# Time mix: inverse roots of the norms by logarithm and exponential on ScalarE

**Profiler page.** The page is one execution under the profiler, slowest core; times in us unless marked ns, Lnnn a source line. Parts: engine busy times, 40 slices in busy tenths (PEclk is TensorE's granted clock), DMA queues, the critical chain, the costliest instruction groups (busy, mean ns, idle before and its releaser), DMA issues. The chain is left out here.

```text
span 4930.4 us, 53834 instructions
## 1 busy us (share of the span) xinstructions
PE 3985.6 (81%) x16610; PEld 1794.6 (36%) x16610; DVE 3336.2 (68%) x4187; ACT 1511.0 (31%) x2168; POOL 1754.0 (36%) x1151
## 2 busy tenths in 40 slices
PE   6998989689977778776765998988986777777668
PEld 2333333267732222221542333333332222222236
DVE  4767676343248888887655777676773888888854
ACT  1323332321112222221312545454452222222232
POOL 1655665510024545453530000000000554545544
PEclk8999999899989999998887999999998998999879
DMA  3111111100020000001033231313201000000000
GB/s 125 50 36 62 34 50 37 69 13 0 1 77 23 16 15 15 15 23 52 17 118 56 54 77 40 74 29 82 50 12 70 23 15 19 19 15 15 15 35 26
DMA packets 73979, 193.96 MB, mean 39 GB/s; under 512 B 11888, under 2 KB 34160, under 8 KB 67440
## 3 DMA queue, kind: packets, MB, share of 16 engines
q1 hardware_dynamic: 69680, 165.57, 12.1%
q0 software_dynamic: 4032, 25.17, 1.5%
HBM read 147.05 MB, written 42.99 MB: 39 GB/s over the span
## 5 line engine op out<-in xcount | busy, mean ns | idle before, releaser
L2356 DVE TENSOR_REDUCE gq_mx<-gq_dve_bank 128x1 f32<-128x512 f32 x1024 | 658.6, 686 | 137.2 <-PE gq_dve_bank L2136 103.1
L2531 ACT ACTIVATE gq_probs<-gq_score 128x1024 f32<-128x1024 f32 x512 | 506.6, 1023 | 507.2 <-PE gq_score L2154 504.7
L1530 POOL TENSOR_TENSOR at_total<-at_total,at_probs 128x1024 f32<-128x1024 f32 x192 | 449.6, 2375 | 68.6 <-ACT at_probs L1490 68.6
L663 POOL TENSOR_TENSOR L1tm_states<-L1tm_states,L1tm_r 128x512 f32<-128x512 f32 x256 | 332.2, 1300 | 324.4 <-DVE L1tm_states L397 323.4
L663 POOL TENSOR_TENSOR L3tm_states<-L3tm_states,L3tm_r 128x512 f32<-128x512 f32 x256 | 332.2, 1300 | 324.3 <-DVE L3tm_states L397 323.2
L1490 ACT ACTIVATE at_probs<-at_score 128x1024 f32<-128x1024 f32 x256 | 250.8, 1022 | 589.6 <-PE at_score L1202 539.3
L2136 PE MATMUL gq_dve_bank<-gq_k_st,gq_q_st 48*128 48x512 f32 x1024 | 258.0, 500 | 125.9 <-DVE gq_mx L2356 98.2
L1371 DVE TENSOR_REDUCE at_mx<-at_dve_bank 128x1 f32<-128x512 f32 x512 | 316.2, 682 | 46.9 <-PE at_dve_bank L1185 44.9
L397 DVE TENSOR_TENSOR_SCAN L3tm_states<-L3tm_w,L3tm_states,L3tm_kv_bank 128x512 f32<-128x512 f32 x256 | 324.9, 1269 | 4.0 <-ACT L3tm_w L568 3.9
L397 DVE TENSOR_TENSOR_SCAN L1tm_states<-L1tm_w,L1tm_states,L1tm_kv_bank 128x512 f32<-128x512 f32 x256 | 324.8, 1269 | 4.0 <-ACT L1tm_w L568 3.9
L2040 POOL CAST gq_q_hi<-gq_qf 128x512 fp32r<-128x512 f32 x16 | 9.8, 610 | 820.1 <-DVEq L2343 820.1
(11 more groups left out here) (402 smaller groups left out, 7933.0 us busy)
## 6 DMA issues: line engine op xcount, KB each, us to landing
at_k_st<-k_parts SPq DMA_DIRECT2D x48, 256.0 KB, 4.5
gq_q_st<-q_parts SPq DMA_DIRECT2D x96, 128.0 KB, 4.3
at_ctxT<-context SPq DMA_DIRECT2D x4, 2048.0 KB, 7.4
k_parts<-at_k_part SPq DMA_DIRECT2D x16, 512.0 KB, 2.6
L1tm_v_st<-v_parts SPq DMA_DIRECT2D x16, 512.0 KB, 3.4
L1cm_mask_b<-L_mask SPq DMA_DIRECT2D x4, 2048.0 KB, 7.2
gq_ctxT<-context POOLq DMA_DIRECT2D x4, 2048.0 KB, 9.5
gq_mask<-L_mask POOLq DMA_DIRECT2D x16, 512.0 KB, 5.3
```

The costliest lines, as they stand in the source:

```text
L663: nc.gpsimd.tensor_tensor(at, at, r[:, ft % 2], ALU.mult).then_inc(rs_done, 1)
L1530: nc.gpsimd.tensor_tensor(heads, probs[unit][:] if kt == 1 else heads, probs[i % 4][:], ALU.add)\
L2356: nc.vector.tensor_reduce(mx[:, h, qt, half:half + 1], full(base)[:], AX_X, ALU.max).then_inc(dve_free, 1)
L2531: nc.scalar.activation(probs[i % 4][:], score[unit][:], ACT.Exp).then_inc(score_free, 1)
```

**Old kernel.**

| what | value |
|---|---|
| time, median of 3 | 4932.25 us (4930.89 to 4935.93) |
| the profiled execution, its time | 4932.09 us |
| the profiled execution, its span | 4930.4 us |
| TensorE (PE) busy | 3985.6 us, 81% |
| VectorE (DVE) busy | 3336.2 us, 68% |
| ScalarE (ACT) busy | 1511.0 us, 31% |
| GpSimd (POOL) busy | 1754.0 us, 36% |
| 1600 to 1800 us, in layer 1's time mix: PE, DVE, ACT busy | 149.70, 170.34, 43.50 us of 200 |

**Computes.**

```python
def _ln(x, w, b):
    m = jnp.mean(x, axis=-1, keepdims=True)
    v = jnp.mean((x - m) ** 2, axis=-1, keepdims=True)
    return (x - m) * jax.lax.rsqrt(v + EPS) * w + b
...
xn = _ln(x, ln1_w, ln1_b)
...
_, outs = jax.lax.scan(step, s0, xs)          # a + w * s for each head, 16 x 16
att = jnp.moveaxis(outs, 0, 1).reshape(b, l, E)
a4 = att.reshape(b, l, H, S)
m = jnp.mean(a4, axis=-1, keepdims=True)
var = jnp.mean((a4 - m) ** 2, axis=-1, keepdims=True)
att = ((a4 - m) * jax.lax.rsqrt(var + EPS)).reshape(b, l, E) * gn_w + gn_b
x = x + att * g @ Wo.T
```

**Modification.** The function `root` on ScalarE takes the logarithm of variance plus epsilon out of PSUM, and then the exponential of minus half of it, which is the inverse root. It stands where the square root stood, for the layer norm (4 per layer) and for the group norm (16 per layer). The reciprocals on VectorE, their places in the lists and their semaphores are gone; VectorE's scaling now waits for ScalarE alone.

```diff
-    GROUP_NORM = ["att", "gmean", "gvar", "grec0", "grec1", "gscale", "out0", "out1", "out2", "out3"]
+    GROUP_NORM = ["att", "gmean", "gvar", "gscale", "out0", "out1", "out2", "out3"]
...
-            names = names + {5: ["gmean"], 8: ["gvar"], 9: ["grec0"], 10: ["grec1"], 11: ["gscale"],
+            names = names + {5: ["gmean"], 8: ["gvar"], 11: ["gscale"],
                              13: ["out0", "out1"], 14: ["out2"], 15: ["out3"]}.get(j, [])
...
-                1: {3: ["lmean"], 7: ["lvar"], 13: ["lrec0"], 14: ["lrec1"], 15: ["lscale"]},
+                1: {3: ["lmean"], 7: ["lvar"], 15: ["lscale"]},
...
-            if name[:4] == "grec":
-                half = slice(int(name[4]) * T // 2, (int(name[4]) + 1) * T // 2)
+            if name == "gscale":
                 dve.wait_ge(gstd_done, n + 1)
-                nc.vector.reciprocal(gstd[:, half], gstd[:, half]).then_inc(grstd_done, 1)
-            if name == "gscale":
-                dve.wait_ge(grstd_done, 2 * n + 2)
...
-            if name[:4] == "lrec":
-                half = slice(int(name[4]) * T // 2, (int(name[4]) + 1) * T // 2)
+            if name == "lscale":
                 dve.wait_ge(std_done, b + 1)
-                nc.vector.reciprocal(std[:, half], std[:, half]).then_inc(rstd_done, 1)
-            if name == "lscale":
-                dve.wait_ge(rstd_done, 2 * b + 2)
...
+        def root(dst, done):
+
+            nc.scalar.activation(dst[:], full()[:], ACT.Ln, bias=eps_t[:]).then_inc(act_free, 1)
+            act.wait_ge(act_free, base[0] + n_act[0] + RING)
+            nc.scalar.activation(dst[:], dst[:], ACT.Exp, scale=-0.5).then_inc(done, 1)
...
             if name == "gvar":
-                nc.scalar.activation(gstd[:], full()[:], ACT.Sqrt, bias=eps_t[:]).then_inc(act_free, 1)
-                freed(gstd_done)
+                root(gstd, gstd_done)
...
             if name == "lvar":
                 wait(act, v_split, (b - 1) * FT + 3)
-                nc.scalar.activation(std[:], full()[:], ACT.Sqrt, bias=eps_t[:]).then_inc(act_free, 1)
-                freed(std_done)
+                root(std, std_done)
```

More of the change, by code:

```diff
@@ L122, in time_mix @@
     dve_full, dve_free, act_full, act_free = (sem(n) for n in ("dve_full", "dve_free", "act_full", "act_free"))
-    centred, squared, std_done, rstd_done, normed, xa_done, xa_first, sx_done, lora_in, lora_done = (
-        sem(n) for n in ("centred", "squared", "std_done", "rstd_done", "normed", "xa_done", "xa_first", "sx_done",
+    centred, squared, std_done, normed, xa_done, xa_first, sx_done, lora_in, lora_done = (
+        sem(n) for n in ("centred", "squared", "std_done", "normed", "xa_done", "xa_first", "sx_done",
                          "lora_in", "lora_done"))
@@ L132, in time_mix @@
     init_done, scan_done, rs_done, red_done = (sem(n) for n in ("init_done", "scan_done", "rs_done", "red_done"))
-    att_done, gcentred, gsquared, gstd_done, grstd_done, gscaled, gated = (
-        sem(n) for n in ("att_done", "gcentred", "gsquared", "gstd_done", "grstd_done", "gscaled", "gated"))
+    att_done, gcentred, gsquared, gstd_done, gscaled, gated = (
+        sem(n) for n in ("att_done", "gcentred", "gsquared", "gstd_done", "gscaled", "gated"))
     MIXES = "wvkrg"
@@ L138, in time_mix @@
     SLOT = {"r": 0, "k": 1, "v": 2, "g": 3}
-    LN = ["lmean", "lvar", "lrec0", "lrec1", "lscale", "sx", "lin", "lora"]
+    LN = ["lmean", "lvar", "lscale", "sx", "lin", "lora"]
     FRONT = LN + ["mixw", "mixv", "dec", "v", "mixk", "mixr", "mixg", "k", "r", "w"]
-    GROUP_NORM = ["att", "gmean", "gvar", "grec0", "grec1", "gscale", "out0", "out1", "out2", "out3"]
+    GROUP_NORM = ["att", "gmean", "gvar", "gscale", "out0", "out1", "out2", "out3"]
     DVE_USES = {"bonus": 1, "gmean": 1, "lmean": 1, **{f"out{i}": 1 for i in range(FT)}, **{"mix" + f: FT for f in MIXES}}
```

**Effect.** The kernel now needs 2.7% less time.

| kernel | median | ratio to the kernel before, 95% interval |
|---|---|---|
| before | 4932.09 us (4 runs) | |
| changed | 4802.28 us (4790.22 to 4806.08, 4 runs) | 0.9733 (0.9721 to 0.9744) |
| changed, a second time | 4808.48 us (4 runs; before 4934.96 us) | 0.9735 (0.9705 to 0.9764) |

The account below looks back on a forecast made before the run. VectorE, in lockstep with TensorE over three kv banks, was taken to bound most of the time mixes. From 4932 us, 138 us of reciprocals less 15% leaves 117 us saved; 7 us ScalarE cost gives 4822 us, range 4797 to 4862.

Parts of the forecast that it names:

- Main cause: Two time mixes: VectorE sets the pace of most of the stage, so removing its reciprocals saves time, 117 us after losses.
- 20.5 us of waits for kv banks: In 204 us holding about one batch, VectorE waits this long, 17.9 us for TensorE, and otherwise is busy almost without gap.
- The gross sum: Two time mixes: reciprocals of 17.3 us per batch, over eight batches, take 138 us off VectorE.
- the 15% taken as lost: Where products of four matmul pairs hold up kv banks, VectorE arrives earlier and waits longer, leaving 117 of 138 us.
- The 7 us charged for ScalarE: Table loads on the path; the added passes, 25 us over 40 roots, are mostly hidden except front, tail and r's bank.
- The reason given for the small cost: A root may need two loads of 1.28 us, but most following decay exponentials then need none, so loads hardly grow.
- The way to the other side: Alternating tables add 3.2 us per root on ScalarE, delaying copies and scans: about 4950 us; chance of slower 0.02.

**Why the prediction was right, and where it missed.**

The prediction was 4822 us, 117 us saved less 7 us of new cost; measured was 4802 us, inside its range of 4797 to 4862 us but only 5 us from its lower end.

**Main cause, right.** The prediction said that VectorE sets the pace of both time mixes, so that the 80 reciprocals taken off it save time. The runs bear it out: with ScalarE's logarithm and exponential added but the reciprocals kept the kernel was 8.4 us slower than before, and with the reciprocals gone and nothing added on ScalarE (the inversion left out) it was 126 us faster. In the changed kernel VectorE is busy 130.6 us less and the kernel takes 129.8 us less. That these two agree so closely is in part chance, as two further differences of opposite sign nearly cancel (below). One reading was off: VectorE was said to be busy almost without a gap beside its 20.5 us of waits for kv banks, but in the 204 us from which these were read it was busy 172.2 us, so it idled another 11 us elsewhere.

**The gross sum, slightly too high.** The prediction added up durations, 138 us. What follows a reciprocal starts 1.65 us after it though its record lasts 1.73 us, so 80 reciprocals are worth 132 us.

**The step that failed: the 15% taken as lost.** The prediction reasoned that VectorE, arriving earlier, would wait longer for TensorE's banks, and so 21 us would not come back. It waits no longer: VectorE's idle time ahead of the multiplication by k, where it waits for the kv banks (the three PSUM banks that TensorE fills for it), was 88.7 us in each layer and is 88.2 and 83.9 us, in a second execution 90.9 and 89.3 us. TensorE waits for a scan to free a bank before it goes on, so when the scans come earlier its matmuls come earlier as well. In one tile of layer 1 four reciprocals less made the stretch from one kv bank wait to the layer norm's scaling 6.49 us shorter, practically their whole length. The two time mixes even gained 140.6 us (133.5 us in a second execution), more than the 122.6 us of VectorE work that left them. A part of the difference is seen: in the mix of r (four passes of VectorE, each out of a bank that TensorE fills), where reciprocals stood ahead of it, TensorE had idled 4.46 us and then worked at a granted clock of 0.63, and VectorE waited for it. Without them TensorE idled 1.25 us and kept the full clock. VectorE's wait there fell by 4.2 us in layer 1 and as much in layer 3, and it fell with the group norm's change alone and not with the layer norm's. Another part is that VectorE waits 7.2 us less over both layers in the mix of w, by the idle time ahead of its passes (40.3 to 33.1 us); why is not shown. The 5.3 us less ahead of the multiplication by k are no steady gain, as the second execution doesn't repeat them. A time mix of one and the same kernel differs by up to 6.6 us between two executions.

**The 7 us charged for ScalarE, right in size as far as the runs can tell.** Of 40 roots only four are waited for, the first layer norm and the last group norm of each layer, and they cost 6.6 us more wait when the reciprocals are kept; the whole kernel is then 8.4 us slower (2 to 14). With the reciprocals gone the cost is not told from nothing: the changed kernel's eight runs average 4 us more than those with a plain square root and no inversion. The reason given for the small cost was half wrong: the decay exponential behind the roots does need a load less often (6 instead of 22), but the number of loads still grows, at roots and decay exponentials together from 55 to 86 and over the whole kernel from 130 to 155. The added loads are hidden within the scans.

**Given back outside the stages.** The attention of layer 2, whose code the change doesn't touch, was 16.8 us longer in the profiled execution. In a second execution it was 13.2 us longer. This was in no step of the prediction. Without it the two profiled executions would have taken about 4787 and 4794 us (estimates: their times of 4804.25 and 4807.11 us less these lengths), below the range. So it is in part luck that the measured time lies inside it.

**The way to the other side** (logarithm and exponential in tables of their own, so that ScalarE holds up the scans, 4950 us, a time for which it gave no sum): its condition came true, its price did not. Every root has two loads. In this timeline of the changed kernel the two norms meet in one tile, with four loads in a row:

```profile
1729.28 1.28 ACT L531 ACT_TABLE_LOAD   x1 [2.16 <-PE L1tm_act_bank L301]
...
1730.58 0.69 ACT L531 ACTIVATE L1tm_std<-L1tm_act_bank,L1tm_eps 128x512 f32<-128x512 f32 x1
1731.28 1.28 ACT L533 ACT_TABLE_LOAD   x1
...
1732.58 0.63 ACT L533 ACTIVATE L1tm_std<-L1tm_std 128x512 f32<-128x512 f32 x1
...
1733.31 1.28 ACT L531 ACT_TABLE_LOAD   x1
1734.60 0.69 ACT L531 ACTIVATE L1tm_gstd<-L1tm_act_bank,L1tm_eps 128x512 f32<-128x512 f32 x1
...
1735.31 1.28 ACT L533 ACT_TABLE_LOAD   x1
...
1736.60 0.63 ACT L533 ACTIVATE L1tm_gstd<-L1tm_gstd 128x512 f32<-128x512 f32 x1
...
1737.14 0.58 ACT L559 ACTIVATE L1tm_r<-L1tm_act_bank 128x512 f32<-128x512 f32 x1
```

The copy of r starts at once behind them. It is held up, as TensorE had finished r's product at 1735.02 us, 2.1 us earlier, but nothing on the way to the layer norm's scaling waits for it: that stretch of this tile got shorter by practically the reciprocals' full length (6.49 us for four). The group norm's root, ready at 1737.23 us, is wanted at 1740.61 us. ScalarE is busy 241.36 of 875.60 us in this time mix and has the room.

**What to carry to other kernels.**

Where two engines hand buffers to each other and the other engine's starts are tied to the slower one, take work that leaves the slower one off in full, and take off a share for longer waits only if the trace shows a wait that doesn't move along: here 76 reciprocals, 125 us from start to start, left the two time mixes, and 140.6 and 133.5 us came back in two executions. Price an instruction by the distance of starts, not by its recorded duration. Work moved to an engine that is a quarter busy cost here only where nothing overlaps it, at the first and the last use in a layer.

**What the runs showed of the hardware that was not expected.**

**Logarithm and exponential took a table load each.** In the groups view of ScalarE in the changed kernel (count, busy, mean of one):

```profile
L531 ACT ACT_TABLE_LOAD x40 | 51.3, 1283 | 13.6 <-PE L3tm_act_bank L301 6.5 <-PE L1tm_act_bank L301 6.5
L533 ACT ACT_TABLE_LOAD x40 | 51.3, 1283 | 0.7
...
L563 ACT ACT_TABLE_LOAD x6 | 7.7, 1283 | 3.8 <-PE L1tm_act_bank L276 1.9 <-PE L3tm_act_bank L276 1.9
```

40 roots, 80 loads; the decay exponential behind them, which had 22 loads before, has 6. The Trainium skill, page "ScalarE: Activation LUTs", section "Table sets: the hidden batching unit", says that a logarithm followed by an exponential needs one load, as one set holds both. Here it was two every time, so for this kernel the measurement decides. The page "ScalarE activation tables: per-element evaluation and per-set limits" of the Trainium skill, section "What a function is on this engine", gives 1283 ns for a switch, and the trace agrees with 1283 ns.

**TensorE's clock after a pause.** In the windows view of the kernel before, three stretches around a product of k:

```profile
1773.00:1777.00 4.00, 0.46 (x2) 0.17 (x2) 4.00 (x5) 0.00 (x0) 1.31 (x2) 0.82 0.00 2
1777.00:1781.00 4.00, 4.00 (x6) 1.90 (x7) 4.00 (x6) 2.20 (x4) 1.22 (x1) 0.50 0.00 0
1781.00:1783.50 2.50, 2.50 (x5) 0.70 (x4) 2.50 (x4) 0.68 (x3) 0.28 (x1) 0.72 0.00 0
```

TensorE was busy 0.46 of the 4 us up to 1777 us, and in the next 4 us, with the product starting at 1777.33 us, the granted clock was 0.50, the lower level of 1.2 GHz: eight matmuls took 6.12 us. The changed kernel, busy 2.43 of the 4 us ahead:

```profile
1747.60:1751.60 4.00, 2.43 (x8) 0.81 (x7) 4.00 (x6) 0.00 (x0) 1.80 (x3) 1.00 0.00 0
1751.60:1755.20 3.60, 3.58 (x9) 1.32 (x8) 3.60 (x6) 1.96 (x3) 1.05 (x1) 1.00 0.00 0
```

Here the clock stayed at 2.4 GHz, and the product took 3.60 us.

**An untouched stage moved.** The attention of layer 2 took 1095.9 to 1103.0 us in the four kernels that keep at least one pair of reciprocals and 1106.7 to 1117.3 us in the four executions without any. One difference is plain: time in which VectorE waited for nothing that the profile shows. Before:

```profile
DVE gq_mx L2356 <- issue: 6.3, 2, 3.2
```

Changed:

```profile
DVE gq_mx L2352 <- issue: 14.9, 4, 4.7
```

It is 13.0 to 14.9 us in all four executions without reciprocals and 6.2 to 6.4 us in the other four. So some 7 to 8 us go with the program; why, no run shows. Another difference is this instruction's wait for its bank from TensorE, 103.1 us before and 109.3 us in the changed kernel. It doesn't go with the reciprocals: it was 108.2 us with ScalarE's part added and the reciprocals kept, and 101.1 us in one of the two executions with the square root and no inversion.
